# A token tower with attention and experts: Relu moved to the copy ahead of the turn, remainders split in halves, banks sent to other partitions

**Profile.** How to read it: one execution, slowest core, us unless ns; L and a number is a source line. 1 busy time by engine, 2 the same in 40 slices (tenths; PEclk the granted TensorE clock), 3 DMA queues, 4 the chain that set the end, 5 groups by cost and what they waited for, 6 DMA issues and landing times.

```text
span 265.2 us, 5873 instructions
## 1 busy us (share of the span) xinstructions
PE 213.3 (80%) x2356; PEld 90.5 (34%) x2356; DVE 162.2 (61%) x363; ACT 104.7 (39%) x188; POOL 80.7 (30%) x122
## 2 busy tenths in 40 slices
PE   0677875899699879985465797999899997989883
PEld 0454432234333434335344341343324232322211
DVE  4232851226975866794556669697888877564251
ACT  1239331033533444240233342736354545454340
POOL 4000663333353344005662325170805050101010
PEclk9999997569979979996575579999999999999999
DMA  7650699999999899630000959085765849395811
GB/s 140 132 158 5 150 202 226 217 209 218 222 218 218 190 226 216 138 79 4 0 0 11 223 130 211 25 200 137 180 156 115 182 104 193 88 205 127 173 42 40
DMA packets 25770, 37.85 MB, mean 143 GB/s; under 512 B 15376, under 2 KB 16592, under 8 KB 25744
## 3 DMA queue, kind: packets, MB, share of 16 engines
q1 hardware_dynamic: 18864, 19.92, 33.6%
q0 software_dynamic: 5216, 16.98, 29.8%
q10 hardware_dynamic: 1664, 0.58, 1.1%
HBM read 17.79 MB, written 2.83 MB: 78 GB/s over the span
## 4 chain that ended last, share of the span: by engine, by line
PE 46%; DVE 18%; DMA 15%; ACT 6%; POOL 5%; issue 5%; SPq 3%; ACTq 1%; DVEq 0%
PE PS L668 10%; PE PS L644 9%; PE PS L807 6%; DMA G<-Gs 6%; DMA xb<-ids_scratch 5%; PE PS L778 4%; PE PS L794 4%; POOL st L388 4%; ACT H L482 3%; DMA wo_s<-wo 2%; SPq L335 2%; DVE Htab L928 2%; DVE lead L1068 2%; PE PS L680 2%; DVE rem L960 2%
## 5 line engine op out<-in xcount | busy, mean ns | idle before, releaser
L228 POOL DMA_DIRECT2D G<-Gs x64 | 33.5, 529 | 67.5 <-ACT Gs L467 58.4
L644 PE MATMUL PS<-A,BD 32*32 32x256 f32 x1024 | 37.6, 434 | 12.2 <-ACT Gs L467 6.5
L1047 DVE SCALAR_TENSOR_TENSOR H2g<-PS,nb_s,WB 128x1024 f32<-128x1024 f32 x24 | 30.7, 1279 | 11.0 <-PE PS L794 10.8
L482 ACT ACTIVATE H<-PS,b_s 128x512 f32<-128x512 f32 x48 | 30.2, 680 | 17.5 <-PE PS L778 17.4
L977 DVE COPY Gs<-PS 128x512 f32<-128x512 f32 x32 | 20.9, 685 | 26.2 <-PE PS L644 15.0
L668 PE MATMUL PS<-G,cnt 128*64 128x512 f32 x128 | 33.8, 661 | 0.0
L467 ACT ACTIVATE Gs<-PS 128x512 f32<-128x512 f32 x32 | 17.6, 595 | 35.4 <-PE PS L644 31.8
L794 PE MATMUL PS<-H,W2s 64*64 64x512 f32 x192 | 26.1, 615 | 5.6 <-ACT H L482 5.6
L778 PE MATMUL PS<-X,W1s 64*128 64x512 f32 x96 | 29.0, 682 | 0.7 <-ACT H L482 0.7
L644 PEld LDWEIGHTS PS<-A,BD 32*32 32x32 f32 x1024 | 16.8, 110 | 29.3 <-issue 12.1
L807 PE MATMUL PS<-H2g,W3s 128*64 128x512 f32 x96 | 25.5, 615 | 0.4 <-DVE H2g L1047 0.4
(11 more groups left out here) (112 smaller groups left out, 311.2 us busy)
## 6 DMA issues: line engine op xcount, KB each, us to landing
G<-Gs POOLq DMA_DIRECT2D x64, 256.0 KB, 8.6
WB<-gate_scratch SPq DMA_DIRECT2D x16, 768.0 KB, 7.8
xb<-ids_scratch SPq DMA_DIRECT2D x8, 256.0 KB, 7.4
h_out<-Y SPq DMA_DIRECT2D x8, 256.0 KB, 6.9
GG<-gate_scratch SPq DMA_DIRECT2D x64, 12.0 KB
vo_scratch<-VOs SPq DMA_DIRECT2D x2, 256.0 KB, 2.1
VOr<-vo_scratch SPq DMA_DIRECT2D x4, 128.0 KB, 3.0
wk_s<-wk SPq DMA_DIRECT2D x2, 128.0 KB, 5.2
```

Source lines behind the costliest of these rows:

```text
L228: eng.dma_start(G2[half % G2_RING][first::8, :, :], Gs[n % GS_RING][:, m, :]).then_inc(sent[n % GS_RING][m], 16)
L482: ins = act.activation(H1[q][:, u * HT:(u + 1) * HT], PS[:, B_L1 + u, :], ACT.Relu, bias=b1_s[:, u, q:q + 1])
L644: ins = pe.matmul(PS[32 * x:32 * x + 32, B_G + i, w * NV:(w + 1) * NV], BD[n % BD_RING][rows, x].rearrange("p c f -> p (c f)")[:, w::2], A ...
L1047: dve.scalar_tensor_tensor(out=H2g[q][:], in0=two_banks(l2_bank(q)), scalar=nb2_s[:, q:q + 1], in1=WB[s % RING][:, q, :], op0=ALU.max, op1 ...
```

**Starting point.**

| what | value |
|---|---|
| median of 3 runs | 265.5 us (265.18 to 265.72) |
| profiled execution, own time | 267.37 us |
| its span, first to last instruction | 265.2 us |
| TensorE / VectorE / ScalarE / GpSimd busy | 80% / 61% / 39% / 30% of the span |
| mean granted TensorE clock | 0.903 of full speed |

**Reference program.**

```python
h = take(weight.T, x)                       # 64 x 128 rows of 64
q, k, v = (layernorm(h) @ W for W in (Wq, Wk, Wv))   # 8 heads of 64
attn = sigmoid(einsum('bifh,bjfh->bijh', q, k) * 8.0)
h = h + relu(einsum('bijh,bjfh->bifh', attn, v).reshape(b * s, -1) @ Wo)
h = h + experts(layernorm(h))               # router, best 2 of 6, three layers
```

**Modification.**

- `home` becomes 4 (m // 2) + 2r + m % 2: banks 0 and 1 of an even unit begin at partitions 0 and 1 of every eight, banks 2 and 3 at 4 and 5; those of an odd unit at 2, 3, 6 and 7. The constants follow, as they call the same function.
- ScalarE's copy of a contraction to `O1` applies the Relu. The table rows then are plain sums, one operation of 256 elements in place of two of 128.
- The remainders, middles and lows of a quarter are split over units: remainder k = 0 at units 8 and 12 and k = 1 at 9 and 13, the lows at 10 and 11 (14 and 15) in place of both at 10 (14), the middles on ScalarE at 9 and 10 (13 and 14) in place of both at 9 (13). Each remainder waits for the low of its own half of the quarter before.

```diff
--- before.py
+++ after.py
@@ -71,7 +71,7 @@
 
 def home(r, m):
 
-    return QT * r + m
+    return 4 * (m // 2) + 2 * r + m % 2
 
 
 def build(nc, x_flat, x_t, consts, tab, wk, wqt, wvt, wo, rw1, rb1, rw2, rb2,
@@ -451,13 +451,12 @@
                 act.wait_ge(o_ps, m + 1)
                 if m >= 2:
                     act.wait_ge(ot_ps, m - 1)
-                act.activation(O1[m % 2][:], PS[:, o_bank(m), :], ACT.Copy).then_inc(o_sb, 1)
-
-            def mid_quarter(q):
-
-                for k in range(VK):
-                    act.wait_ge(rem_ok, VK * q + k + 1)
-                    act.activation(Hmid[:, k, :, q * FB:(q + 1) * FB], rem[:, k], ACT.Copy).then_inc(mid_ok, 1)
+                act.activation(O1[m % 2][:], PS[:, o_bank(m), :], ACT.Relu).then_inc(o_sb, 1)
+
+            def middle(q, k):
+
+                act.wait_ge(rem_ok, VK * q + k + 1)
+                act.activation(Hmid[:, k, :, q * FB:(q + 1) * FB], rem[:, k], ACT.Copy).then_inc(mid_ok, 1)
 
             for n in range(UNITS):
                 for j in (0, 1):
@@ -465,11 +464,12 @@
                         bank_sent(act, n - GS_RING, j)
                     act.wait_ge(g_ps, QT * n + BANK_ORDER.index(j) + 1)
                     act.activation(Gs[n % GS_RING][:, j, :], PS[:, B_G + j, :], ACT.Copy).then_inc(gs_act, 1)
-                if n % UPF == 1 and n > 2 * UPF:
-                    mid_quarter(n // UPF - 2)
+                if n % UPF in (1, 2) and n > 2 * UPF:
+                    middle(n // UPF - 2, n % UPF - 1)
                 for m in contraction_after(n):
                     o_evac(m)
-            mid_quarter(NF - 2)
+            for k in range(VK):
+                middle(NF - 2, k)
             for m in range(4 * (NF - 1), 4 * NF):
                 o_evac(m)
 
@@ -919,16 +919,10 @@
                 fg, j = divmod(m, 4)
                 dve.wait_ge(ot_ps, m + 1)
                 for k in range(VK):
-                    f0 = fg * FB + 2 * j
                     o = Htab[:, k].rearrange("p b (f2 u f) -> p f2 u f b", u=2, f=FB // 2)[:, fg, :, 2 * j:2 * j + 2, :]
                     e = table[:, k].rearrange("p (f2 u f) -> p f2 u f", u=2, f=FB // 2)[:, fg, :, 2 * j:2 * j + 2]
-                    for f in range(2):
-                        src = PS[:, B_OT + m % 2, (2 * f + k) * P:(2 * f + k + 1) * P].rearrange(
-                            "p (u b) -> p u b", u=2)
-                        ins = dve.scalar_tensor_tensor(
-                            out=o[:, :, f, :], in0=src, scalar=0.0,
-                            in1=e[:, :, f].unsqueeze(2).broadcast_to([P, 2, NB]), op0=ALU.max, op1=ALU.add)
-                    ins.then_inc(h_tab, 1)
+                    src = PS[:, B_OT + m % 2, :].rearrange("p (f k u b) -> p k u f b", k=VK, u=2, b=NB)[:, k]
+                    dve.tensor_tensor(o, src, e.unsqueeze(3).broadcast_to([P, 2, 2, NB]), ALU.add).then_inc(h_tab, 1)
 
             def mixture_weights(n):
 
@@ -950,22 +944,20 @@
                                                  scalar=cst[0:D, C_BM + 2 + u:C_BM + 3 + u], in1=b3t[:, u, :],
                                                  op0=ALU.mult, op1=ALU.add).then_inc(bias_dve, 1)
 
-            def remainders(q):
+            def remainder(q, k):
 
                 f = slice(q * FB, (q + 1) * FB)
                 dve.wait_ge(h_tab, VK * 4 * (q + 1))
                 if q >= 1:
-                    dve.wait_ge(lo_ok, VK * q)
-                for k in range(VK):
-                    dve.tensor_tensor(rem[:, k], Htab[:, k, :, f], upper(Htab[:])[:, k, :, f], ALU.subtract)\
-                       .then_inc(rem_ok, 1)
-
-            def lows(q):
+                    dve.wait_ge(lo_ok, VK * (q - 1) + k + 1)
+                dve.tensor_tensor(rem[:, k], Htab[:, k, :, f], upper(Htab[:])[:, k, :, f], ALU.subtract)\
+                   .then_inc(rem_ok, 1)
+
+            def low(q, k):
 
                 f = slice(q * FB, (q + 1) * FB)
-                for k in range(VK):
-                    dve.wait_ge(mid_ok, VK * q + k + 1)
-                    dve.tensor_tensor(Hlo[:, k, :, f], rem[:, k], Hmid[:, k, :, f], ALU.subtract).then_inc(lo_ok, 1)
+                dve.wait_ge(mid_ok, VK * q + k + 1)
+                dve.tensor_tensor(Hlo[:, k, :, f], rem[:, k], Hmid[:, k, :, f], ALU.subtract).then_inc(lo_ok, 1)
 
             bd(0)
             bd(1)
@@ -982,9 +974,11 @@
                 mixture_weights(n)
                 if n % UPF == 0 and n >= 2 * UPF:
                     table_rows(n - UPF - 1)
-                    remainders(n // UPF - 2)
-                if n % UPF == 2 and n > 2 * UPF:
-                    lows(n // UPF - 2)
+                if n >= 2 * UPF:
+                    if n % UPF < 2:
+                        remainder(n // UPF - 2, n % UPF)
+                    else:
+                        low(n // UPF - 2, n % UPF - 2)
                 for m in contraction_after(n):
                     if m % 4:
                         table_rows(m - 1)
@@ -999,10 +993,12 @@
                                       ALU.is_equal).then_inc(oh_b, 1)
 
             table_rows(4 * (NF - 1) - 1)
-            remainders(NF - 2)
+            for k in range(VK):
+                remainder(NF - 2, k)
             one_hot_ids(0)
             one_hot_ids(1)
-            lows(NF - 2)
+            for k in range(VK):
+                low(NF - 2, k)
             for m in range(4 * (NF - 1), 4 * NF):
                 table_rows(m)
```

**Predicted.** The prediction took the software queue of G<-Gs transfers to be full and to cap TensorE's savings: 3.5 up to the last second halves, + 0.4 tail, − 0.3 clock = 3.6 us off 265.5, giving 261.9 us, range 256.0 to 264.8.

**Effect.** Run time went down by 3.6%.

The changed kernel ran at a median of 258.88 us (255.31 to 260.03), the kernel before beside it at 265.61; the ratio is 0.9637 (95% interval 0.956 to 0.9714). Forecast was 261.9 with a range of 256.0 to 264.8: both medians lie in the range, 0.9637 of 265.5 (255.9 us) lies just under it, and the gain, about 7 us by the medians, is twice the 3.6 that was forecast.

What follows compares the result with a forecast made beforehand.

Steps and rivals of the forecast that it cites:

- Banks: Software queue G<-Gs: alternating partition halves was taken to change transfer time by 0, within −0.29 to +0.07 us a turn.
- transfers overlap: Rival, chance 0.28: transfers overlap at a turn, so the queue no longer caps TensorE; 258.7 us, or 256.4 at the bound.
- the 3.5: Overlap rival's first term at its bound of −0.29 us a turn: unit 3's transfers land 3.5 us earlier.
- the 5.2: TensorE's path shortened by up to 5.17 us: 2.88 from the waits at units 10 and 14, 2.29 from full clock.
- the 0.4: Tail: last turn loses its 0.26 us wait for rows and the last block is 0.14 us shorter.
- the Trainium skill's 6%: Estimate for the queue from concurrent transfers gaining 6%: a unit in 4.6 us and a time of 258.8.
- the 258.7 for −0.1 us a turn: Overlap rival's milder size: unit 3 lands 1.2 us earlier, gain 1.2 + 5.2 + 0.4 = 6.8 us.
- The cap by the queue: Last contraction's second halves wait for transfers ending at 108.4 to 109.2, limiting the gain there to 3.5 us, not 5.2.
- The split: Remainders by halves at units 8 and 12: TensorE regains 1.44 of 1.48 us, twice, 2.88 us; moved halves cost nothing.
- The clock: Matmuls behind units 10 and 14 return to full clock without the 1.48 us wait: 2.29 us, other end 0.
- Relu: ScalarE's 16 copies of O1 with Relu for Copy: price 0 to 84 ns each, taken as 0.
- The sums: Table rows on VectorE as sums of 256: a block in 0.80 us instead of 1.06, 0.26 us less for each.

Runs made afterwards that it cites:

- e4: Changed kernel with banks 0 and 2 in one half of eight partitions, 1 and 3 in the other, turning at every second transfer: 261.94 us, 0.9872 to before.
- e2: Changed kernel with only the banks put back at their old partitions: 265.54 us against 266.72 for the kernel before, ratio 0.9974.
- e7: The unaltered changed kernel measured a second time beside the kernel before: 259.32 us against 267.02, ratio 0.9735.
- e1: Kernel before with only the banks' partitions changed: 263.68 us against 266.72, ratio 0.9925.
- e3: Kernel before with only the Relu on ScalarE's copy and the table rows as sums of 256: 266.57 us against 266.72, ratio 1.0013.
- e9: Changed kernel with the table-row sums running over the two neighbouring features innermost: 256.22 us against 266.08 for the kernel before, ratio 0.9621.
- e6: Changed kernel with the loads of the first two steps' ids sent only after the first four contractions: 258.26 us beside 259.32 for the changed kernel.
- e8: Changed kernel with both the later id loads and the features innermost: 254.79 us against 266.08 for the kernel before, ratio 0.9555.

**Why the prediction was right or wrong.**

**Banks: wrong, and the main error.** The step was "I take 0: the mean of 1.235 us over all 64 gives 4.94 for four, no less than 4.87, so no overlap at a turn is visible". That mean holds the same one turn in four as the 4.87 it was set against, so it could not show one. The prediction's own bounds, from landings with and without a turn, were −0.29 to +0.07 us, and the turn costs −0.26 on average ((4.15 − 4.94)/3), near the bound's end (after, e4). The forecast's case was thus not the one that came; its rival, *transfers overlap*, was, which had 256.4 at the bound. That the median is 258.88 lies in the rival's other terms: in the first trace the first contraction came 1.9 us earlier for the 3.5, the stretch from there to the last contractions was 4.4 us shorter for the 5.2, and behind that nothing was gained for the 0.4. By the Trainium skill (SBUF — State Buffer, "Can I just issue two DMAs to hit both halves?") two concurrent transfers, one to a tile at partition 0 and one to a tile at partition 64, gain 6% over a single one. The figure does not carry over to this pattern, transfers that follow each other on one queue and each go to 16 partitions, eight apart: here 1.235 against 1.04 us is 19%. That the prediction's estimate by the Trainium skill's 6%, 258.8 us, meets the median is luck, and so is the 258.7 for −0.1 us a turn: the four transfers took 4.15 us and not 4.6.

**The cap by the queue: right in kind, wrong in size.** e2 is the case that the sum described, and of its 3.6 us the runs had 2.2 at most (the interval from 0.9918). In its trace 1.3 of the forecast 3.5 us were there as the second halves began: the last transfer landed at 111.2, not at 108.8. From unit 4's last landing in that trace (54.13) 44 transfers took 1.30 us each, not 1.22 to 1.235; why is open. That the new wait lowers the clock, sized at −0.3 us, cost 1.2 us in the 8 matmuls and 0.5 in the turn behind it there, and nothing behind e4's wait of 1.25 us.

**The split: right, a little smaller.** 1.15 us at each of two units, for 1.44; of the 0.29 us between, 0.26 is what the rows were to give. The moved halves cost nothing, as argued: the second remainder at 68.32 delays no one.

**The clock: right in kind, not in every execution.** Of 2.29 us the first trace got back 1.5, at unit 10 alone; e7 got both. Over the eight traces with the split, the 16 contraction matmuls behind units 10 and 14 ran at full clock (3.65 us in the timeline) at 8 of 16 places, and took 4.16 to 5.10 at the others; in the three without it (before, e1, e3) they took 3.98 to 4.74 at all six. The sum had counted in full what came at half of the places.

**Relu: right**, 596 ns. The reason given for it does not carry: one line through a row of Sigmoid and a row of Copy takes for granted the same fixed 170 ns that it was to show.

**The sums: wrong.** "I take 0.80" for a block, from sums that write densely; the rows write 256 bytes apart, and the block took 1.05. The old operations' own row, 381 ns for 128 elements where a dense line gives about 0.29, was the hint. With the order of e9 the term is there: 0.76 us a block, and 0.5 us in the tail for the 0.4 forecast. In the changed kernel the tail gained nothing: from the last contractions' start to the first gather it is 12.6 us, as before (108.76 to 121.38).

**How the parts add.** Banks alone shorten the stage by 2.8 us, the rest alone by nothing, both by 6.4 and 7.5: each takes away what hides the other. The ratios of the runs, 0.9925 and 0.9974 alone and 0.9637 and 0.9735 together, say the same. The prediction drew the pair in its rival, where the queue no longer caps TensorE, and not in its sum. What stays open is how a turn makes the transfers faster. The packets of all 64 took 66.4 us of the 16 engines' span (25.9% of 256.4) in place of 79.0, so they became shorter; the runs show by how much, not by what means, nor that two transfers run at once.

**What to carry to other kernels.**

When a transfer queue is full, work out where it ends before you count what another engine saves, and ask which edits move that end; two edits that each bring little can be each other's condition. An estimate of an effect must come from rows with more and with less of it; a mean that holds the usual amount of it says nothing. For the price of an operation take a row with the same step between written elements, not only the same count.

**What the runs showed that was not expected.**

- Transfers that go to partitions 0 to 3 and 4 to 7 of every eight in turn are faster: some 250 GB/s with a turn at each (45 to 55 us in the kernel after), 212 to 225 with one in four (40 to 80 us in the kernel before).
- A VectorE sum of 256 numbers takes 603 ns when each lies 256 bytes from the last (605 when it reads SBUF and not PSUM), 426 when two neighbours are written together.
- In e2 the queue's packets were all but gone after 110 us (DMA share 0.04 from 110.0 to 110.5, 0.00 to 111.0), and the last landing came at 111.2: the end of the packets is not the landing.
- 512 KB of other loads beside the full queue cost the first contraction some 4 us, twice their share of the bytes (in the single traces of e6 and e8).
- The same 16 matmuls in untouched code took 2.00 us in two traces and 3.4 to 3.8 in the others; single runs of the kernel before lay between 263.8 and 269.9 us, where the prediction had put the noise at 0.2%, from three.
- In three traces (e3, e8, e9) TensorE stood still for 3.03, 1.38 and 1.20 us inside a unit, waiting for nothing that the profile shows.
